# Attention with a graph message layer: the product with v of a block of eight units done in one step, with a new table of steps

### Which function is being tuned?

```python
h = jnp.maximum(_layernorm(x, axis=-1), 0.0)
# _L0_gnn_ref
q = split_heads(h @ Wq.T + bq); k = split_heads(h @ Wk.T + bk); v = split_heads(h @ Wv.T + bv)
scores = jnp.einsum('bhqd,bhkd->bhqk', q, k) * scale
scores = jnp.where((adj == 0)[None, None, :, :], -jnp.inf, scores)
out = jnp.einsum('bhqk,bhkd->bhqd', jax.nn.softmax(scores, axis=-1), v)
x = x + out.transpose(0, 2, 1, 3).reshape(b, n, D_MODEL) @ Wo.T + bo
h = jnp.maximum(_layernorm(x, axis=-1), 0.0)
# _L1_gnn_ref
mi = jnp.einsum('bkd,od->bko', h, Wi)
mj = jnp.einsum('bkd,od->bko', h, Wj)
x = x + deg[None, :, None] * (mi + b) + jnp.einsum('ij,bjo->bio', a, mj)
```

### Which lines change?

The eight key tiles of a block's product, which lay in steps 10 to 16 after the block's first unit (one in each of five steps, two in step 15, one in step 16), all lie in step 12, and no side piece may lie in that step. The tables of front, tail and neighbour sums are new, and a tail entry names its four steps one by one. The residual x1 is written into base, where the final sum is made, and no longer into a buffer of its own; so the output product's epilogue waits for the stores of base, in two semaphores. The layernorm statistics begin six steps ahead of the transposes, not seven, and the load of v is issued at steps 0 and 5, not 1 and 9.

```diff
--- before.py
+++ after.py
@@ -64,17 +64,18 @@
-FRONT = ((17, 18, 20, 22), (27, 30, 33, 37), (43, 45, 49, 50), (52, 53, 54, 55))
-TAIL = (31, 47, 1, 15)
-SUMS = (28, 29, 32, 34, 35, 36, 38, 39)
-PV = (10, 11, 12, 13, 14, 15, 15, 16)
+FRONT = ((7, 8, 9, 11), (17, 18, 19, 21), (39, 40, 41, 43), (49, 50, 51, 53))
+TAIL = ((37, 45, 46, 47), (48, 56, 57, 59), (1, 13, 14, 15), (16, 23, 24, 25))
+SUMS = (26, 27, 29, 30, 31, 32, 33, 35)
+PV = (12, 12, 12, 12, 12, 12, 12, 12)
 FRONT_ALONE = tuple(tuple(8 + 4 * n + i for i in range(4)) for n in range(4))
-TAIL_ALONE = (None, None, 1, 5)
+TAIL_ALONE = (None, None, (1, 10, 11, 12), (5, 14, 15, 16))
 SUMS_ALONE = tuple(range(17, 25))
 PV_ALONE = (10, 10, 10, 10, 11, 11, 11, 11)
@@ -105,16 +106,18 @@
         for n in fronts:
             pieces += [(at, kind, n) for at, kind in zip(front_steps[n][1:], "qkv")]
         for m in self.tails:
-            pieces += [(tail_steps[m], "o", m), (tail_steps[m] + 10, "m", 2 * m), (tail_steps[m] + 11, "m", 2 * m + 1)]
+            o, _, first, second = tail_steps[m]
+            pieces += [(o, "o", m), (first, "m", 2 * m), (second, "m", 2 * m + 1)]
         if prev:
             pieces += [(s, "a", i) for i, s in enumerate(sums)]
         self.pieces = sorted(pieces, key=lambda p: p[0])
         assert len({p[0] for p in pieces}) == len(pieces) and self.pieces[-1][0] < steps - 3
+        assert not own or not any(8 * k + at == p[0] for p in pieces for k in range(-2, BLOCKS) for at in PV)
         self.copies = [p[1:] for p in self.pieces if p[1] in "ma"]
     def turn_step(self, job):
-        return self.front_steps[job[1]][0] if job[0] == "front" else self.tail_steps[job[1]] + 9
+        return self.front_steps[job[1]][0] if job[0] == "front" else self.tail_steps[job[1]][1]
     def fill(self, kind, index):
@@ -165,7 +168,7 @@
         out |= {n: tails for n in ("xbias", "x1done")}
         out |= {n: 2 * tails for n in ("m32", "msghi", "msglo", "self", "scaled", "base")}
         if self.prev:
-            out |= {"sum32": NT, "result": NT, "stored": 64}
+            out |= {"sum32": NT, "result": NT, "stored0": 16, "stored": 48}
         if self.own:
             out |= {n: UNITS for n in ("scores", "masked", "exp", "copy0", "copy1")}
             out |= {n: BLOCKS for n in ("pv", "invunit", "inv", "invtp", "invt", "o32", "ohi", "olo")}
@@ -244,7 +247,6 @@
         o16 = sb("o16", [P, 2, KC, N], F16)
         x_in = sb("x_in", [P, 2, 2, D], F32)
-        x1 = sb("x1", [P, 2, D], F32)
         stats = sb("stats", [P, 16, 6], F32)
         mean_var = sb("mean_var", [P, 16, 2], F32)
         var_eps = sb("var_eps", [P, 16], F32)
@@ -337,6 +339,7 @@
             "base",
             "sum32",
             "result",
+            "stored0",
             "stored",
             "qk0",
@@ -348,9 +351,9 @@
         s_arrive = sem("s_arrive")
         go = {e: sem(f"s_go_{e}") for e in ("pe", "act", "dve", "sp")}
-        def x1_of(plan, m):
-            return x1 if plan.own or m == 2 else v32
+        def x1_of(m):
+            return base[:, 2 * m:2 * m + 2, :]
         def h_lo(eng, r, order):
@@ -385,10 +388,7 @@
             eng.tensor_scalar(copy, copy, deg[:, tile:tile + 1], 1.0 / W_SCALE, ALU.mult,
                               ALU.mult).then_inc(r.now["scaled"], 1)
             eng.wait_ge(r.now["scaled"], i)
-            if r.plan.prev and tile == 0:
-                eng.wait_ge(r.now["stored"], 64)
-            eng.tensor_tensor(base[:, tile, :], copy, x1_of(r.plan, tile // 2)[:, tile % 2, :],
-                              ALU.add).then_inc(r.now["base"], 1)
+            eng.tensor_tensor(base[:, tile, :], copy, base[:, tile, :], ALU.add).then_inc(r.now["base"], 1)
         def side_bank(plan, kind, index):
@@ -472,7 +472,7 @@
             def store(r, i, b):
                 sp.wait_ge(r.now["result"], 2 * i + 2)
                 sp.dma_start(out_t[bass.ds(b - 1, 1), :, 2 * i:2 * i + 2, :].rearrange("b p t c -> p (b t) c"),
-                             base[:, 2 * i:2 * i + 2, :]).then_inc(r.now["stored"], 16)
+                             base[:, 2 * i:2 * i + 2, :]).then_inc(r.now["stored" if i else "stored0"], 16)
             def a_round(r, b):
                 for i in range(0 if r is SETUP else 2):
@@ -483,7 +483,7 @@
                     load_qk(r, 1, r.now["qk1"])
                 for s in range(r.plan.steps):
                     for g in range(KC):
-                        if r.plan.own and s == PV[-1] - 16 + 8 * g + 1:
+                        if r.plan.own and s == max(0, PV[-1] - 15 + 8 * g):
                             load_v(r, g)
                     for i, _ in r.plan.norms_at(s, -2):
                         if i + 2 < len(r.plan.norms):
@@ -775,7 +775,7 @@
                     if r.known("hhi", order):
                         act.wait_ge(*r.count("hhi", order))
                         act.wait_ge(*r.count("hlo", order))
-                source = x_in[:, order % 2, :, :] if job[0] == "front" else x1_of(r.plan, job[1])[:, :, :]
+                source = x_in[:, order % 2, :, :] if job[0] == "front" else x1_of(job[1])[:, :, :]
                 i = 2 * order + t
                 op = nc.scalar.activation(h32[:, t, :], source[:, t, :], ACT.Relu, bias=neg_mean[:, i:i + 1],
                                           scale=rstd[:, i:i + 1])
@@ -969,13 +969,12 @@
                 norm = r.plan.norms.index(("tail", m))
                 dve.wait_ge(r.now["side"], r.plan.fill("o", m))
                 dve.wait_ge(r.now["xbias"], order + 1)
-                if r.known("base", order) and not (order and r is REST):
-                    last = r.plan.norms.index(("tail", r.plan.tails[order - 1])) + 1 if order else 0
-                    dve.wait_ge(*r.count("relu", last))
-                    dve.wait_ge(*r.count("base", 2 * order))
+                if r.plan.prev and m < 2:
+                    dve.wait_ge(r.now["stored" if m else "stored0"], 48 if m else 16)
+                elif r.known("stored", 0):
+                    dve.wait_ge(*r.count("stored", 0))
                 nc.vector.scalar_tensor_tensor(
-                    out=x1_of(r.plan, m)[:, :, :], in0=bank[:, :].rearrange("p (t c) -> p t c", t=2),
+                    out=x1_of(m)[:, :, :], in0=bank[:, :].rearrange("p (t c) -> p t c", t=2),
                     scalar=1.0 / W_SCALE, in1=x_in[:, norm % 2, :, :], op0=ALU.mult, op1=ALU.add).then_inc(r.now["x1done"], 1)
                 dve.wait_ge(r.now["x1done"], order + 1)
@@ -989,7 +988,7 @@
                     normalise(r, k)
                     if not r.plan.own:
                         o_lo(dve, r, k)
-                for order, job in r.plan.norms_at(s, -7):
+                for order, job in r.plan.norms_at(s, -6):
                     statistics(r, order, job)
                 for order, _ in r.plan.norms_at(s, -5):
                     negative_mean(r, order)
@@ -1090,7 +1089,7 @@
                         o_lo(pool, r, k)
                 for m in r.plan.piece_at(s, "o", -1):
                     x_bias(r, m)
-                for order, _ in r.plan.norms_at(s, -7):
+                for order, _ in r.plan.norms_at(s, -6):
                     inverse_deviation(r, order)
                 if r.plan.own:
                     for order, _ in r.plan.norms_at(s, r.plan.split):
```

### What does the profiler show before the change?

One profiled execution on the slowest core, in us unless ns is written; L12 is line 12 of the kernel. 1 busy time (PEld: TensorE's weight loads), 2 busy tenths in 40 slices (PEclk: granted clock), 3 DMA queues, 4 the chain that ended last, 5 costly groups with the idle time before them and its releaser, 6 DMA issues.

```text
span 1536.8 us, 34293 instructions
## 1 busy us (share of the span) xinstructions
PE 1446.5 (94%) x12864; PEld 970.7 (63%) x12864; DVE 1157.6 (75%) x2324; ACT 1165.3 (76%) x2098; POOL 548.4 (36%) x805
## 2 busy tenths in 40 slices
PE   4699999999999998999999998899999999999996
PEld 3466666676567665676656765567666676556654
DVE  6598878768886776866888686786878768886773
ACT  4498878878887786877878687786878878886772
POOL 1112433434244441444424353243433434233322
PEclk9799999999999998999999999999999999999999
DMA  6811161111710134111441116111161111700000
GB/s 210 192 41 37 32 150 41 43 55 34 154 42 29 49 93 98 40 35 50 102 91 43 42 30 150 44 43 42 43 148 39 43 56 35 153 22 15 29 1 28
DMA packets 107152, 100.85 MB, mean 66 GB/s; under 512 B 5856, under 2 KB 90336, under 8 KB 106976
## 3 DMA queue, kind: packets, MB, share of 16 engines
q1 hardware_dynamic: 106976, 98.53, 25.2%
HBM read 64.95 MB, written 33.55 MB: 64 GB/s over the span
## 4 chain that ended last, share of the span: by engine, by line
PE 79%; DVE 8%; issue 6%; ACT 4%; POOL 1%; DMA 1%; SPq 0%; POOLq 0%; DVEq 0%; ACTq 0%
PE t_ps L567 24%; PE o_ps L583 15%; PE s_ps L556 13%; PE side_ps L692 7%; PE side_ps L680 6%; PE side_ps L642 5%; PE side_ps L652 3%; PE side_ps L667 2%; DVE probs L911 2%; DVE probs_t L918 2%; ACT probs L756 2%; PE side_ps L626 1%; PE o_ps L591 1%; ACT h_t L788 1%; DMA probs<-in_w_t 1%
## 5 line engine op out<-in xcount | busy, mean ns | idle before, releaser
L911 DVE CUSTOM_DVE_ANT_0 probs<-s_ps,mask_add 128x1024 f32<-128x1024 f32 x512 | 626.2, 1223 | 294.3 <-PE s_ps L556 254.9
L756 ACT ACTIVATE probs<-probs,neg_max 128x1024 f32<-128x1024 f32 x512 | 589.7, 1152 | 143.2 <-DVE neg_max L911 139.8
L567 PEld LDWEIGHTS t_ps<-ident,probs 128*128 128x128 f32 x4096 | 480.5, 142 | 136.4 <-DVE probs_t L918 23.6
L567 PE MATMUL t_ps<-ident,probs 128*128 128x128 f32 x4096 | 546.0, 275 | 20.2 <-DVE probs_t L918 13.6
L762 ACT COPY probs_t<-t_ps 128x512 f32<-128x512 f32 x512 | 296.5, 579 | 96.8 <-PE t_ps L567 94.1
L918 DVE COPY probs_t<-t_ps 128x512 f32<-128x512 f32 x512 | 348.2, 680 | 4.0 <-PE t_ps L567 4.0
L556 PE MATMUL s_ps<-k_op,q_op 128*128 128x512 f16 x1024 | 309.8, 385 | 20.9 <-DMA k_op<-qk_next 11.5
L583 PE MATMUL o_ps<-probs_t,v_op 128*32 128x256 f32 x4096 | 313.5, 390 | 0.0
L369 POOL TENSOR_TENSOR o<-o 128x256 f16<-128x256 f32 x62 | 43.3, 699 | 358.7 <-DVE o L933 358.7
L556 PEld LDWEIGHTS s_ps<-k_op,q_op 128*128 128x128 f16 x1024 | 84.2, 98 | 111.5 <-DVE neg_max L911 54.5
L583 PEld LDWEIGHTS o_ps<-probs_t,v_op 128*32 128x32 f32 x4096 | 88.0, 108 | 86.5 <-issue 74.5
(11 more groups left out here) (79 smaller groups left out, 1235.8 us busy)
## 6 DMA issues: line engine op xcount, KB each, us to landing
x_in<-in_x SPq DMA_DIRECT2D x64, 256.0 KB, 2.9
qk_next<-qk SPq DMA_DIRECT2D x64, 256.0 KB, 2.3
q_op<-qk_next SPq DMA_DIRECT2D x60, 256.0 KB, 6.5
k_op<-qk_next SPq DMA_DIRECT2D x60, 256.0 KB, 7.3
v_next<-v SPq DMA_DIRECT2D x32, 256.0 KB, 2.2
v_op<-v_next SPq DMA_DIRECT2D x16, 512.0 KB, 5.5
out<-base SPq DMA_DIRECT2D x32, 256.0 KB, 2.2
probs_t<-in_adj SPq DMA_DIRECT2D x8, 512.0 KB, 12.7
```

The costliest lines, as they stand in the source:

```text
L567: mm = pe.transpose(t_ps[:, half, P * j:P * j + P], probs[:, buffer(u), P * k:P * k + P], ident32[:, :])
L756: nc.scalar.activation(at, at, ACT.Exp, bias=neg_max[:, u:u + 1], scale=-1.0, accum_out=row_sum[:, u:u + 1]).then_inc(r.now["exp"], 1)
L911: nc.vector.tensor_tensor_reduce(out=probs[:, buffer(u), :], in0=s_ps[:, u % 2, :], in1=mask_add[:, 2 * qb + qt, :], scale=-1.0, scalar=3e ...
```

### How fast was the old version?

| | before |
|---|---|
| time, median of 3 runs | 1539.02 us (1538.84 to 1540.55) |
| span of the profiled execution | 1536.8 us |
| mean granted TensorE clock | 0.986 |
| PE busy (matmul) | 1446.5 us, 94% |
| ScalarE (ACT) busy | 1165.3 us, 76% |
| VectorE (DVE) busy | 1157.6 us, 75% |
| GpSimd (POOL) busy | 548.4 us, 36% |
| chain that ended last | PE 79%, DVE 8%, issue 6%, ACT 4% |

### Did it help?

The edit cost 6.0% of the run time.

The changed kernel takes 1630.76 us (median of 4 runs, 1629.09 to 1631.36) against 1538.98 us before: the ratio is 1.0595 (95% interval 1.058 to 1.061), 6% slower. Its profiled execution has a span of 1628.5 us at a mean granted clock of 0.982 (before 1536.8 us at 0.986), so 91.7 us are to be found.

A forecast was written before the change was run, and what follows sets the result against it. TensorE was taken to set the time in the steady rounds. Of 12 us saved a round 6 were lost, so six rounds left 36 us off 1539 us: 1503 us, range 1478 to 1528.

The forecast's parts named there:

- The saving: Entering and leaving the product on TensorE: 5.19 us a block before, 3.69 after; 12 us a round, 96 us in all.
- the loss of 6 us a round: Full rounds: bare steps and a wait at the first neighbour sum cost 6 us a round; 36 us of gain are left.
- bare steps: 16 a full round with neither product nor side piece: TensorE 1.30 us, VectorE 1.90 us, up to 9.6 us back.
- the six that stand alone: Isolated bare steps of a full round: nearly free, as VectorE catches up during long steps, about one unit ahead.
- one wait at the first neighbour sum: Wait for the last message at the first neighbour sum, counted within the loss of 6 us a round.
- The first and last rounds: Each has 32 bare steps; no gain was counted there.
- The forecast's worst case: VectorE and ScalarE, late after product steps, set the pace: 12 us back in full rounds, 19 in two others; slower 0.08.

### Why was the prediction wrong?

The main cause: the change shortened TensorE's own work by 12.0 us a round, as forecast, but made TensorE wait 21.8 us a round more, because with the product in one step of eight the other seven are too short to cover the chain of mask, exponential and copies on VectorE and ScalarE, and because the new table puts dependent pieces right behind each other. The kernel went from 1538.98 to 1630.76 us (ratio 1.0595); 1503 us, faster, were forecast.

- **The saving was right.** The forecast took 0.25 us for entering and leaving a group of key tiles and 0.43 us for each tile, so 3.69 us a block instead of 5.19 and 12 us a round. The gathered product takes 3.69 us, and TensorE's own steps of a round add up to 163.8 us after and 175.8 before. The Trainium skill, "TensorEngine Tiling (Array Packing)", section "Key Properties", says that changing the tiling mode drains TensorE. The traces agree in kind: matmuls on 128x32 tiles between matmuls on 128x128 cost 0.25 us a group, whatever the length of the group; that the price is a drain was not measured apart.
- **The step that failed: the loss of 6 us a round.** Against the 12 us saved the forecast set waits in bare steps (with neither product nor side piece, 16 of the 64 of a round), each priced by VectorE's busy time of 1.90 us against TensorE's 1.30 us, and one wait at the first neighbour sum. What it counted came out near its price: 5.3 us a round in bare steps, none of it in the six that stand alone, and 1.3 us at the first neighbour sum. What failed is that it let every step with a side piece pass as covered by TensorE and put its wait at nothing. Measured are 21.8 us more a round, and only about 5 us of it in bare steps and the like. The rest lies in steps with side pieces: 8.2 us in the first product behind an h (the layernorm's output, which TensorE transposes in one step and ScalarE copies to h_t for the next), 3.5 in the steps of h, 3.1 in v behind q and k, 1.7 in the neighbour sums.
- **Why busy times misled.** VectorE's and ScalarE's busy shares fell, from 75% and 76% to 71% and 72%; neither was short of time on average. What counts is the latency of an in-order chain against the few steps it has. With transposes of h in a step of 1.75 us and a product one step later, ScalarE's copy of h_t (0.99 us) comes behind the exponential, and TensorE waited 0.99 us for it. A lone key tile of 0.68 us in each of these steps was the cover, and looked like overhead: with the new table kept and the product spread again, TensorE's waits for h_t fell from 59.8 us to 9.4.
- **Both halves cost.** With only the product gathered in the old table the kernel took 1619.76 us, with the rest of the change (the new table above all) and a spread product 1596.34 us. The new table has k one step behind q, so that ScalarE waits for GpSimd to finish with q's buffer, and the first neighbour sum one step behind the last message; the forecast saw the second and priced it within its 6 us, and did not look for the first.
- **That it is the chain, and not TensorE,** was shown by running mask and exponential over half the keys (half of the softmax left out, TensorE's work unchanged): 119 us less in the changed kernel, 34 us less in the one before. Nor is it the clock: between the ends of the loop the granted clock was 1.00, the 2.4 GHz level, in the changed kernel as in the one before.
- **The first and last rounds**, for which the forecast counted neither gain nor loss, lost 11.1 us, and 13.2 us with the rest behind the last. They have 33 and 32 bare steps, where the kernel before had 11 and 4.
- **The forecast's worst case was the right mechanism at too low a price.** It had VectorE and ScalarE idle through each product step, late after it and setting the pace, for 12 us in a full round and 19 us in the first and last; the 19 us are 32 bare steps at 0.60 us, busy time again. Its 1553 us lay 78 us too low, mainly since 21.8 us came back in a full round.
- **What the forecast's idea is worth when covered.** Groups of 3, 2, 2 and 1 key tiles, in a table that leaves no run of short steps, took 1497.79 us (0.9735 of before); with groups of 3, 1, 2 and 2 and the next unit's scores ahead of each group 1485.46 us (0.9661). The length of the groups counts against the entries saved: in the old table pairs took 1529.53 us, fours 1599.11 and all eight 1619.76. Whether more buffers for scores and exponentials, with which VectorE and ScalarE could run further ahead, would cover the gathered product was not run.

### What carries over to other kernels?

Work on the engine that sets the pace is also the cover of everybody else's latency: before gathering small pieces of it to save their entries, ask step by step what each of the emptied steps still has to hide, and count the chain's latency, not the other engines' busy time. Gather only as far as no run of steps falls below the pace of the other engines, and refit the table of steps with the group length. Here pairs gained a little in the old table and groups of up to three with a table fitted to them gained most; fours, run in the old table alone, and all eight, even in another table (1566.68 us), lost. When a wait at one place is removed by reordering an in-order queue, look where it comes out: with the transposes and the copy of h moved ahead of the exponential, the wait of the product behind h fell by 7.8 us a round, but all waiting by only 2.2 us (1611.68 us).

### What did the runs show of the hardware?

TensorE's steps are very regular: at a granted clock of 1.00 a step that waits for nothing repeats to 0.02 us over the six rounds of the loop, so its length can be added up from its pieces, and what is beyond that is a wait. The price of a group of 128x32 matmuls among 128x128 ones was 0.25 us for groups of one, two, three, four and eight key tiles alike.
